# A decoder layer with a mixture of experts: the first four expert tiles chosen and fetched ahead of the last sequences

## The chip, the core and the metric

The kernel runs on one core of a Trainium2 chip. The core's engines run side by side and wait for each other through semaphores: TensorE (PE in the profile) multiplies matrices into PSUM, VectorE (DVE) and ScalarE (ACT) work elementwise, GpSimd (POOL) does elementwise work and issues gathers and scatters, SyncE (SP) issues transfers between HBM and the on-chip SBUF. The metric is the time of one execution in microseconds of the device; lower is better.

## What is computed

```
x: (16 sequences, 256 tokens, 256)
x = x + window_attention(layernorm(x))        # windows of 8 tokens, 16 heads, shifted by 4
x = x + cross_attention(layernorm(x), ctx)    # 16 heads of 64, context of 77 rows
t = layernorm(x)                              # 4096 tokens
top1 = argmax(t @ router_w + router_b)        # one of 8 experts for each token
a, g = split(t @ w1[top1] + b1[top1])         # 256 -> 2 * 1024
x = x + (a * sigmoid(g)) @ w2[top1] + b2[top1]    # 1024 -> 256
```

All data is float32. Each token goes through one expert only, so the tokens are sorted by expert on the chip.

## The kernel before

`decoder_layer` calls `trunk`, which does attention and the router, and then `experts`. Each is a block of its own with one instruction stream for each engine, written in order by hand; at the end of a block every engine waits until the others have finished theirs.

**Trunk.** The 16 sequences are treated one after the other (`turn(g, more)`, four groups `g` of four, `b` is the place within the group, `j` the sequence). Window attention is done for a whole group, one group ahead; in the last group (`more` is False) there is none. For each sequence TensorE computes scores (S0 to S7), values (PV0 to PV7), the output projection (X2a and `output_second`) and, one turn late, the router of the sequence before: turned tokens (XN3), logits (LOG), ranks (RANK). VectorE follows the same items: `head_outputs` takes a PV item out of one of two PSUM buffers, `residual2` adds the residual in two halves with their statistics, `choose` finds the expert, `ranks` and `place` the row of each token in the list of its expert. GpSimd turns the variance into a scale (`norm3`), stores the normalised and the plain tokens to `tokens` in HBM (`store_tokens`), and scatters the token numbers into `ids` in HBM by their rows (`scatter_ids`). SP loads keys and values of the next sequence; ScalarE rounds the keys (`round_keys`) and evaluates exponentials and copies. After sequence 15 the last turn does that sequence's router at once, since no turn follows: `norm3`, XN3., LOG., `choose`, RANK., `place`, `scatter_ids`.

**Experts.** The tokens are cut into 23 tiles: 16 of up to 256 tokens (BIG) and 7 of up to 128. `locate` on VectorE works out from `counts`, the tokens of each expert, which expert each tile belongs to (`tile_ei`, then `located` is 1) and where its token numbers begin (`tile_rowi`, `located` is 2). SP then fetches the expert's weights in three pieces of 1 MB (w1 in two, w2), the token numbers (`load_ids`) and biases; GpSimd gathers the token rows (`gather`), adds the output bias (`bias_x2`) and scatters results (`scatter`).

Matmuls are done in three passes of a rounded format: ScalarE makes the rounded part of weights (`high_part`), tokens (`high_tokens`) and gated values (`gate_high`), VectorE the remainder (`low_part`, which writes over the raw weights, `low_tokens`, `gate_low`). TensorE does `hidden(t, q)` for four quarters q of the 1024 hidden columns, and `down(t, q)`; ScalarE the sigmoid, VectorE the product (`gate`) and the end of the tile (`finish`). The stages of tile t + 1 are interleaved with those of tile t: `tile(t)` on TensorE is hidden 2, down 0, hidden 3, down 1 of tile t, the transposes of tile t + 2's tokens (`turn_tokens`), hidden 0 of tile t + 1, down 2, hidden 1 of t + 1, down 3. On VectorE it is

```
gate(t, 2); low_part(t + 1, 1); gate_low(t, 2); gate(t, 3); low_part(t + 1, 2); gate_low(t, 3)
gate(t + 1, 0); low_tokens(t + 2); gate_low(t + 1, 0); gate(t + 1, 1); finish(t)
low_part(t + 2, 0); gate_low(t + 1, 1)
```

hidden(t, 0) waits for low_part(t, 0), low_part(t, 1) and low_tokens(t); down(t, q) for gate_low(t, q), and down(t, 0) also for finish(t - 1). At the start of the block GpSimd clears `b1r`, the biases' rows of the small tiles, with a memset.

Line numbers in the profile that the text uses: L980 `residual2`, L1018 end of `place`, L1351 end of ranks, L1712 the memset of `b1r`, L1744 the first copy in `locate`, L1803 `low_part`, L1820 `gate`, L1831 `gate_low`, L1901 `high_part`, L1991 `turn_tokens`, L2015 `hidden`.

## Time and profile before

| | |
|---|---|
| median of three runs | 1212.43 us (1211.43 to 1212.61) |
| the profiled execution | 1209.7 us |
| its span, first to last instruction | 1208.0 us |
| TensorE busy | 1085.5 us (90%) |
| VectorE busy | 839.7 us (70%) |
| ScalarE busy | 585.1 us (48%) |
| GpSimd busy | 666.2 us (55%) |
| mean granted TensorE clock | 0.976 |

The page of the profile describes the one profiled execution. A row of a timeline gives the start of an instruction in us from the span's start, its length, the engine, the line of the kernel, the operation, the tile it writes and those it reads, the shape, a count of merged instructions, and in brackets how long the engine was idle before it and what ended that. An engine's instructions overlap a little, so that the distance between two starts is what one costs in a row of them. The granted clock is a share of 2.4 GHz; 0.50 is 1.2 GHz.

### The profile page before, as it was taken

The page shows a single profiled execution, that of the slowest core. Times are in us where ns is not written, and L with a number is a line of the kernel's source. Part 1 is how long each engine was busy: PE and PEld are TensorE (multiplying, and loading weights), DVE is VectorE, ACT ScalarE, POOL GpSimd, SP SyncE. Part 2 cuts the span into 40 slices and gives each one's busy share as a digit, 9 for nine tenths or more (in the row PEclk, how much of TensorE's full clock was granted, in tenths as well). Part 3 has the DMA queues.
Part 4 walks back from the last instruction along what each step waited for, and adds up shares of the span by engine and source line. Part 5 has one row for each costly group of instructions (what it writes and reads, how often), then busy time and mean ns, then how long its engine had stood idle before and what let it go on. Part 6 is the DMA issues. An engine that isn't in the chain of part 4 may idle for free. (4 is left out here: it accounts for less than half of the span.)

```text
span 1208.0 us, 21256 instructions
## 1 busy us (share of the span) xinstructions
PE 1085.5 (90%) x7718; PEld 913.0 (76%) x7718; DVE 839.7 (70%) x1517; ACT 585.1 (48%) x1000; POOL 666.2 (55%) x527
## 2 busy tenths in 40 slices
PE   4999689999899999998999999932999999999997
PEld 2655457778767777776778888832999999999886
DVE  4599446878648877658785454453877877878996
ACT  1254432445514444524545444502766676666673
POOL 6258207758437685548585333243266666764773
PEclk9999899999999999999999999965999999999999
DMA  8533301111121111210111211006767656655781
GB/s 192 150 125 121 105 21 46 44 35 38 33 42 47 40 30 48 45 22 29 30 43 42 50 49 36 22 19 233 265 232 260 214 207 254 254 197 199 272 314 37
DMA packets 94020, 134.09 MB, mean 111 GB/s; under 512 B 40929, under 2 KB 75444, under 8 KB 88029
## 3 DMA queue, kind: packets, MB, share of 16 engines
q1 hardware_dynamic: 78813, 111.68, 28.4%
q0 software_dynamic: 15104, 21.06, 6.2%
q8 instruction: 62, 1.02, 0.4%
q14 instruction: 41, 0.34, 0.1%
HBM read 111.50 MB, written 23.91 MB: 112 GB/s over the span
## 5 line engine op out<-in xcount | busy, mean ns | idle before, releaser
L1803 DVE TENSOR_TENSOR wlow<-wraw,whigh 128x2048 fp32r<-128x2048 f32 x69 | 164.9, 2390 | 5.7 <-ACT whigh L1901 5.6
L2015 PE MATMUL psH<-xhigh,whigh 128*128 128x256 f32 x512 | 146.1, 285 | 2.8 <-DVE wlow L1803 1.4
L1901 ACT ACTIVATE whigh<-wraw 128x2048 fp32r<-128x2048 f32 x69 | 132.5, 1920 | 26.8 <-DMA wraw<-in_L_ffn_w 26.8
L2015 PE MATMUL psH<-xlow,whigh 128*128 128x256 f32 x512 | 144.5, 282 | 0.0
L2015 PE MATMUL psH<-xhigh,wlow 128*128 128x256 f32 x512 | 144.4, 282 | 0.0
L1392 PEld LDWEIGHTS psD<-vo,pT 128*128 128x128 f32 x1024 | 124.8, 193 | 24.2 <-issue 20.5
L1392 PE MATMUL psD<-vo,pT 128*128 128x128 f32 x1024 | 134.9, 279 | 6.9 <-issue 5.2
L1680 POOL TENSOR_TENSOR idle<-e_less 128x1 f32<-128x1 f32 x42 | 56.4, 1343 | 131.6 <-DVE ys L1855 131.3
L746 ACT ACTIVATE pT<-psA 77x512 f32<-77x512 f32 x128 | 76.0, 593 | 71.4 <-PE psA L1374 68.9
L474 POOL TENSOR_TENSOR ve<-mv,eps 128x2 f32<-128x2 f32 x32 | 6.2, 195 | 188.3 <-DVE mv L986 120.2
L702 ACT ACTIVATE o2T<-psA 128x512 f32<-128x512 f32 x64 | 38.2, 597 | 141.8 <-PE psA L1402 141.2
L2015 PEld LDWEIGHTS psH<-xhigh,whigh 128*128 128x128 f32 x512 | 97.6, 191 | 3.6 <-DVE xlow L1809 1.8
L2015 PEld LDWEIGHTS psH<-xhigh,wlow 128*128 128x128 f32 x512 | 97.5, 190 | 0.0
L2015 PEld LDWEIGHTS psH<-xlow,whigh 128*128 128x128 f32 x512 | 97.4, 190 | 0.0
L1917 ACT ACTIVATE sig<-psH,b1s 128x256 f32<-128x256 f32 x128 | 53.8, 472 | 76.2 <-PE psH L2015 76.2
L2048 PE MATMUL psY<-whigh,ghigh 128*128 128x256 f32 x312 | 90.0, 289 | 0.1
L1156 PE MATMUL psW<-wqkv,xnT 128*128 128x512 f32 (+1 forms) x256 | 88.3, 488 | 1.6 <-ACT xnT L609 1.6
L2048 PE MATMUL psY<-wlow,ghigh 128*128 128x256 f32 x312 | 88.2, 283 | 0.0
L2048 PE MATMUL psY<-whigh,glow 128*128 128x256 f32 x312 | 88.0, 282 | 0.0
L1820 DVE SCALAR_TENSOR_TENSOR gated<-psH,b1s,sig 128x256 f32<-128x256 f32 x128 | 56.0, 479 | 41.2 <-ACT sig L1917 41.0
L900 DVE TENSOR_REDUCE nm<-psD 128x4 bf16<-128x308 f32 x128 | 61.2, 478 | 33.5 <-PE psD L1262 29.5
L1706 POOL DMA_INDIRECT out<-ys,ids_now x39 | 70.9, 1817 | 9.2 <-issue 9.0
(269 smaller groups left out, 2904.7 us busy)
## 6 DMA issues: line engine op xcount, KB each, us to landing
wraw<-in_L_ffn_w SPq DMA_DIRECT2D x69, 1024.0 KB, 6.8
tokens<-out_rows POOLq DMA_DIRECT2D x32, 256.0 KB, 6.4
kT<-k_cols SPq DMA_DIRECT2D x16, 308.0 KB, 2.8
vo<-v_rows SPq DMA_DIRECT2D x16, 308.0 KB
xb<-in_x SPq DMA_DIRECT2D x32, 128.0 KB
b2s<-in_L_ffn_b SPq DMA_DIRECT2D x23, 128.0 KB
k_cols<-qT SPq DMA_DIRECT2D x4, 616.0 KB
v_rows<-pT SPq DMA_DIRECT2D x4, 616.0 KB
```

Of the source, the lines that this page charges most:

```text
L746: then(act, nc.scalar.activation(pT[0:CTX, u % 4, :], ps[0:CTX, :], ACT.Exp, scale=D2 ** -0.5), a_done, value)
L900: then(dve, nc.vector.tensor_reduce(nm[:, t, 4 * m:4 * m + 4], ps[:, 0:4 * CTX].rearrange("p (h k) -> p h k", h=4), axis=X, op=ALU.max, ne ...
L1156: ins = mm(dst, xnT[:, c, i, :], wqkv[:, c, cols], start=c == 0, stop=c == KC - 1)
L1392: ins = mm(ps[:, m * P:(m + 1) * P], pT[:, (2 * w + m % 2) % 4, (m // 2) * N + t * P:(m // 2) * N + (t + 1) * P], vo[:, 4 * w + m, :], sta ...
L1680: nc.gpsimd.tensor_tensor(idle[:, i:i + 1], e_less_8[:, 0:1], e_less_8[:, 0:1], ALU.add)
L1706: nc.gpsimd.indirect_dma_start(out=out.rearrange("b n c -> (b n) c"), out_offset=bass.IndirectOffsetOnAxis(ap=ids_now[:, t, half:half + 1] ...
L1803: tt(wlow[k][:, i, :], wraw[k][:, i, :], whigh[par][:, i, :].bitcast(F32), ALU.subtract)\
L1820: ins = nc.vector.scalar_tensor_tensor(gated[:, q % 2, c, :], psH[:, q % 2 * PAIR + c, 0, :], b1s[:, par, q * PAIR + c:q * PAIR + c + 1], ...
L1901: nc.scalar.activation(whigh[par][:, i, :], wraw[k][:, i, :], ACT.Copy).then_inc(w_high[i], 1)
L1917: ins = nc.scalar.activation(sig[:, q % 2, c, :], psH[:, q % 2 * PAIR + c, 1, :], ACT.Sigmoid, bias=b1s[:, t % BDEPTH, k:k + 1])
L2015: ins = mm(psH[:, q % 2 * PAIR + c, part, :], lhs, rhs, start=i == 0, stop=i == len(passes) - 1)
L2048: ins = mm(psY[:, half, 0:C], lhs[:, q, c, half * P:(half + 1) * P], rhs[:, KC, k * C:(k + 1) * C], start=k == 0 and i == 0, stop=k == HC ...
```

## The change

Four full tiles are chosen once 13 sequences have been placed (`choose_early`, on VectorE at the end of the turn of sequence 13, in which sequence 12 is placed). SP fetches the weights of the first two in the next turn, in front of the keys of sequence 15 (`load_early_weights`), and the token numbers of all four behind that sequence's values (`load_early_ids`). GpSimd gathers their tokens in the last turn (`gather_early`). ScalarE rounds the three pieces of tile 0 at the end of its last turn, VectorE splits two of them inside its last turn (`low_early`). The buffers for this lie over those of the window attention, which the last group doesn't use. The memory that both blocks use now (the router's among it) is allocated for both.

The router of sequence 15 leaves the trunk: its steps (`scale_last`, `normalise_last`, `turn_last`, `keep_last`, `logits_of_last`, `choose_last`, `ranks_of_last`, `place_last`, `store_last`, and `scatter_ids` of the last two sequences) stand among the instructions of expert tile 0. `locate` is divided into `count_units`, `share_tiles`, `find_experts` and `find_rows`, for the other 19 tiles, which stand in tiles 0 and 1; it no longer needs the copies of its prefix sums. The ids of tile 4 are loaded when `find_rows` is done, then those of tile 5 and so on. The tiles' number, sizes and arithmetic stay as they are. The diff, cut:

```
+EARLY = 4
+assert all(IS_BIG[:EARLY])
+LATE_BIG, LATE = BIG - EARLY, NT - EARLY
+SLOT_OF = [sum(IS_BIG[:t]) - EARLY if IS_BIG[t] else LATE_BIG + t - sum(IS_BIG[:t]) for t in range(NT)]
+CHOSEN_AT = 13
...
         ident = keep("ident", [P, P])
         identb = keep("identb", [P, P], BF16)
+        with ExitStack() as same:
+            def place(name, shape, dt=F32):
+                return same.enter_context(nc.sbuf_tensor(name, shape, dt))
...
+            wraw = [place(f"wraw{i}", [P, PIECES, HC * C]) for i in range(2)]
+        with ExitStack() as same:
...
+                ("passed_by", [P, EARLY, 1 + E], F32), ("chosen", [P, EARLY, E], F32), ("early_shift", [P, E], F32),
+                ("early_e", [P, EARLY], F32), ("early_row", [P, EARLY], F32),
+                ("early_ei", [P, EARLY], I32), ("early_rowi", [P, EARLY], I32))}
...
+            def load_early_weights():
+
+                sp.wait_ge(early_chosen, 1)
+                for t in range(2):
+                    e = sp.value_load(early_ei[0:1, t:t + 1], min_val=0, max_val=E - 1)
+                    for i in range(KC):
+                        src = w1[bass.ds(e, 1), i * P:(i + 1) * P, :].rearrange("a p n -> p (a n)")
+                        sp.dma_start(wraw[t][:, i, :], src).then_inc(w_in[i][t], 16)
+                    src = w2[bass.ds(e, 1)].rearrange("a (k p) n -> p (a k) n", p=P)
+                    sp.dma_start(wraw[t][:, KC, :].rearrange("p (k n) -> p k n", k=HC), src).then_inc(w_in[KC][t], 16)
...
+            def load_early_ids():
+
+                sp.wait_ge(early_chosen, 2)
+                for i in range(2):
+                    sp.wait_ge(scattered[i], SCATTERED * ((CHOSEN_AT + 1 - i) // 2 + 1))
+                for t in range(EARLY):
+                    row = sp.value_load(early_rowi[0:1, t:t + 1], min_val=0, max_val=E * REGION - ET)
+                    sp.dma_start(ids_now[:, t, :], ids[bass.ds(row, ET), :].rearrange("(p k) a -> p (k a)", k=2))\
+                        .then_inc(ids_in[t], 16)
...
+                    if not more and b == GB - 2:
+                        load_early_weights()
...
+                    if not more and b == GB - 2:
+                        load_early_ids()
...
+            def gather_early():
+
+                for i in range(2):
+                    pool.wait_ge(tokens_stored[i], SCATTERED * ((CHOSEN_AT + 1 - i) // 2 + 1))
+                for t in range(EARLY):
+                    pool.wait_ge(ids_in[t], 16)
+                    for half in range(2):
+                        nc.gpsimd.indirect_dma_start(
+                            out=xs[:, t, half, :], out_offset=None, in_=tokens[0:CHOSEN_AT * N, :],
+                            in_offset=bass.IndirectOffsetOnAxis(ap=ids_now[:, t, half:half + 1], axis=0),
+                            bounds_check=CHOSEN_AT * N - 1, oob_is_err=False).then_inc(xs_in[t], 16)
...
                     if last:
-                        norm3(j)
-                        store_tokens(j, b)
-                        scatter_ids(j - 1, b - 1)
-                        scatter_ids(j, b)
+                        gather_early()
...
                     else:
-                        norm3(j, b)
-                        normed_turned("XN3.", xT3, j, b, last)
+                        for i in range(PIECES):
+                            act.wait_ge(w_in[i][0], 16)
+                            nc.scalar.activation(whigh[0][:, i, :], wraw[0][:, i, :], copy).then_inc(w_high[i], 1)
...
+            def choose_early():
+
+                stt = nc.vector.scalar_tensor_tensor
+                s.done(nc.vector.memset(bound[:], 0.0))
...
+                for k, step in enumerate((1, 2, 4)):
...
+                then(dve, nc.vector.tensor_copy(early_ei[:], early_e[:]), early_chosen, 1)
...
+                then(dve, nc.vector.tensor_copy(early_rowi[:], early_row[:]), early_chosen, 2)
+
+            def low_early(i):
+
+                dve.wait_ge(w_high[i], 1)
+                tt(wlow[0][:, i, :], wraw[0][:, i, :], whigh[0][:, i, :].bitcast(F32), ALU.subtract).then_inc(w_split[i], 1)
...
+                    if last:
+                        low_early(0)
                     residual2(0, g, j, b, last)
...
+                    if last:
+                        low_early(1)
                     residual2(1, g, j, b, last)
...
-                    if last:
-                        logits("LOG.", j, b, last)
-                        choose(j)
-                        ranks("RANK.", j, b, last)
-                        place(j, b, g * 2 + b // 2)
+                    if not more and b == GB - 3:
+                        choose_early()
...
-                    if last:
-                        turn_normed(out_rows[:, b % 2, :, 0:C], "XN3.", j, b, normed3, j + 1, last)
-                        take_a("XN3.", j, b, last)
-                        logits("LOG.", j, b, last)
-                        ranks("RANK.", j, j, b, last)
...
             sp.wait_ge(b1_stored, 32)
-            sp.wait_ge(located, 1)
-            first, second = expert(0), expert(1)
+            for t in range(BDEPTH):
+                load_bias(t, expert(t))
+            third = expert(2)
             for i in range(PIECES):
-                load_piece(0, first, i)
-            sp.wait_ge(located, 2)
-            for i in range(2):
-                sp.wait_ge(scattered[i], SCATTERED * (B // 2 + 1))
-            for t in range(DEPTH):
-                load_ids(t)
-            third = expert(2)
-            sp.wait_ge(rows_cleared, 1)
-            load_bias(0, first)
-            load_bias(1, second)
-            load_bias(2, third)
-            sp.wait_ge(xs_in[0], gathered(0))
-            for i in range(PIECES):
-                load_piece(1, second, i)
-            for i in range(KC):
                 load_piece(2, third, i)
...
-                if exists(t + 4):
+                if exists(t + 4) and t > 0:
                     sp.wait_ge(xs_in[slot], gathered(t))
                     load_ids(t + 4)
-                if exists(t + 2):
-                    e = expert(t + 2)
-                    load_piece(t + 2, e, KC)
+                if exists(t + 2) and t > 1:
+                    load_piece(t + 2, expert(t + 2), KC)
...
                     load_bias(t + 3, later)
+                if t == 0:
+                    load_piece(3, later, KC)
+                    sp.wait_ge(located, 2)
+                    for i in range(2):
+                        sp.wait_ge(scattered[i], SCATTERED * (B // 2 + 1))
+                    load_ids(4)
...
+            scale_last()
+            for i in range(2):
+                for half in range(2):
+
+                    nc.gpsimd.dma_start(ys[0:1, i, half, :], b2[0:1, :]).then_inc(y_stored[i], 16)
+            store_last()
+            scatter_ids(LAST - 1)
+            for t in range(BDEPTH):
+                bias_x2(t, t)
+            scatter_ids(LAST)
             nc.gpsimd.memset(b1r[:], 0.0).then_inc(rows_cleared, 1)
             pool.wait_ge(tokens_stored[0], 32 * (B // 2 + 1))
             pool.wait_ge(tokens_stored[1], 32 * (B // 2 + 1))
-            for t in range(DEPTH):
-                gather(t, t, first=True)
-                if t == 1:
-                    for i in range(2):
-                        for half in range(2):
-
-                            nc.gpsimd.dma_start(ys[0:1, i, half, :], b2[0:1, :]).then_inc(y_stored[i], 16)
...
             def tile(t, slot, par):
-                bias_x2(t, slot)
+                if t >= BDEPTH:
+                    bias_x2(t, slot)
...
-            def locate():
...
+            def count_units():
+
+                s.done(stt(left_counts[:], taken[:], -float(ET), counts[:], ALU.mult, ALU.add))
...
+                s.done(reduce(parts[:, 0], cmp[:, :, 1::2], axis=X, op=ALU.add))
+                s.done(stt(parts[:, 1], parts[:, 0], -2.0, units[:], ALU.mult, ALU.add))
+                s.done(nc.vector.memset(late_bound[:], 0.0))
+                s.done(nc.vector.tensor_copy(late_bound[:, 0, :, 4:4 + E], parts[:]))
+                prefix(slice(0, 2))
+
+            def share_tiles():
...
+                prefix(slice(0, 2))
+
+            def find_experts():
...
                 then(dve, nc.vector.tensor_copy(tile_ei[:], tile_e[:]), located, 1)
...
+            def find_rows():
...
+                    if t == 0 and q == 2:
+                        place_last()
+                    if t == 0 and q == 3:
+                        count_units()
+                    if t == 1 and q == 2:
+                        find_experts()
+                    if t == 1 and q == 3:
+                        find_rows()
                     if exists(t + 1):
                         low_part(t + 1, 1 - par, q - 1)
                     early_low(t, q)
...
+                    if t == 0:
+                        share_tiles()
                     if exists(t + 2):
                         low_tokens(t + 2, par)
...
-            locate()
-            low_part(0, 0, 0)
-            low_part(0, 0, 1)
+            over_experts = [P, 2, E]
...
+            def choose_last():
...
+                then(dve, nc.vector.tensor_copy(onehotb[:], onehot[:]), onehot_ready, LAST + 1)
+
+            def place_last():
+
+                dve.wait_ge(last_ranks, 1)
...
+                then(dve, nc.vector.tensor_copy(rowi[:, LAST % 2], row[:]), routed, LAST + 1)
+
             low_tokens(0, 0)
+            low_part(0, 0, 2)
             dve.wait_ge(bias_in[0], 32)
             gate(0, 0)
-            low_part(0, 0, 2)
             gate_low(0, 0)
             low_tokens(1, 1)
             gate(0, 1)
+            choose_last()
             low_part(1, 1, 0)
             gate_low(0, 1)
...
-            for i in range(KC):
-                high_part(0, 0, i)
+            def normalise_last():
...
+            def keep_last():
+                act.wait_ge(last_turned, 1)
+                nc.scalar.activation(xT3[:].rearrange("p k n -> p (k n)"), psR[:], ACT.Copy).then_inc(last_kept, 1)
+
             high_tokens(0, 0)
-            high_part(0, 0, KC)
+            normalise_last()
             act.wait_ge(h_done, 2)
             sigmoids(0, 0)
             high_tokens(1, 1)
             gate_high(0, 0)
+            keep_last()
             high_part(1, 1, 0)
             sigmoids(0, 1)
             gate_high(0, 1)
...
             def tile(t, slot, par):
                 hidden(t, 2)
                 turn_gated(t, 1)
                 down(t, 0)
+                if t == 0:
+                    ranks_of_last()
                 hidden(t, 3)
                 turn_gated(t, 2)
                 down(t, 1)
...
             turn_tokens(0)
             hidden(0, 0)
             turn_tokens(1)
+            turn_last()
             hidden(0, 1)
+            logits_of_last()
             tiles(tile)
```

`count_units` has 11 instructions (three of them on 256 or 128 elements a partition), `share_tiles` 11, `find_experts` 8, `find_rows` 7, `choose_early` 18, of which a tensor_scalar and two casts.

## Rows read from the trace of the kernel before

**Rows 1.** The page's part 2: tenths of TensorE's busy time in 40 equal slices.
```profile
PE   4999689999899999998999999932999999999997
```

**Rows 2.** TensorE's timeline: start, length, instruction, count, idle time before and what ended it.
```profile
792.70 0.19 PE L1351 MATMUL psD<-onehotb,ones 128*128 128x8 bf16 x2
...
836.93 1.11 PE L1991 MATMUL psT<-ident,xs 128*128 128x128 f32 x4 [34.31 <-DMA xs<-tokens,ids_now]
...
839.45 0.58 PE L2015 MATMUL psH<-xhigh,whigh 128*128 128x256 f32 x1 [1.41 <-DVE xlow L1809]
...
858.40 0.36 PE L2015 MATMUL psH<-xhigh,whigh 128*128 128x256 f32 x1 [1.43 <-DVE wlow L1803]
...
875.96 0.36 PE L2015 MATMUL psH<-xhigh,whigh 128*128 128x256 f32 x1
```

**Rows 3.** VectorE's timeline from the last sequence into the planning.
```profile
792.89 0.42 DVE L980 TENSOR_TENSOR out_rows<-psW,x 128x256 f32<-128x256 f32 x1 [2.02 <-PE psW L1330]
...
795.28 0.17 DVE L1018 CAST rowi<-row 128x2 uint32<-128x2 f32 x1
...
804.78 0.06 DVE L1796 MEMSET seed<- 128x1 f32 x1 [0.85 <-PEq L149]
...
806.25 6.01 DVE L1744 COPY ends<-parts 128x16 f32<-128x16 f32 x1
...
812.30 0.17 DVE L1791 COPY ends<-ends 128x2 f32<-128x2 f32 x1
...
817.04 0.54 DVE L1763 TENSOR_TENSOR passed<-slot_no,ends 128x128 f32<-128x128 f32 x2
```

**Rows 4.** GpSimd's timeline at the seam.
```profile
778.06 1.01 POOL L512 DMA_INDIRECT ids<-id_now,rowi  x1 [0.30 <-issue]
...
806.99 5.24 POOL L1712 MEMSET b1r<- 128x6144 bf16 x1
...
833.12 1.02 POOL L1688 DMA_INDIRECT xs<-tokens,ids_now  x1 [0.31 <-issue]
```

**Rows 5.** ScalarE's timeline at the seam.
```profile
785.36 0.60 ACT L702 ACTIVATE o2T<-psA 128x512 f32<-128x512 f32 x1 [2.04 <-PE psA L1402]
...
824.98 1.91 ACT L1901 ACTIVATE whigh<-wraw 128x2048 fp32r<-128x2048 f32 x1 [26.23 <-DMA wraw<-in_L_ffn_w]
```

**Rows 6.** VectorE's timeline in expert tile 0.
```profile
847.58 2.28 DVE L1803 TENSOR_TENSOR wlow<-wraw,whigh 128x2048 fp32r<-128x2048 f32 x1
849.78 0.68 DVE L1831 TENSOR_TENSOR glow<-gated,ghigh 128x512 fp32r<-128x512 f32 x1
...
850.98 0.86 DVE L1820 SCALAR_TENSOR_TENSOR gated<-psH,b1s,sig 128x256 f32<-128x256 f32 x2
851.77 2.28 DVE L1803 TENSOR_TENSOR wlow<-wraw,whigh 128x2048 fp32r<-128x2048 f32 x1
```

**Rows 7.** Stretches: length, busy time by engine, granted clock, DMA share, GB/s.
```profile
795.00:796.00 1.00, 0.00 (x0) 0.00 (x0) 0.38 (x3) 0.20 (x1) 0.55 (x3) 0.97 0.00 0
...
843.00:844.00 1.00, 1.00 (x8) 1.00 (x7) 0.00 (x0) 0.00 (x0) 0.78 (x1) 0.64 0.96 378
...
850.00:860.00 10.00, 8.57 (x72) 8.36 (x72) 9.57 (x13) 7.50 (x12) 0.00 (x0) 1.00 1.03 393
...
900.00:950.00 50.00, 50.00 (x425) 50.00 (x424) 39.91 (x48) 31.74 (x47) 33.36 (x21) 1.00 0.62 219
```

**Rows 8.** Timelines of four engines in the turn of sequence 14.
```profile
739.09 0.18 DVE L964 RECIPROCAL rden<-psD 128x4 f32<-128x4 f32 x1 [1.45 <-PE psD L1392]
...
739.48 1.27 POOL L467 TENSOR_TENSOR xb<-xb,bproj_b 128x512 f32<-128x512 f32 x1
...
741.54 1.06 PE L1392 MATMUL psD<-vo,pT 128*128 128x128 f32 x8
...
757.89 1.44 ACT L688 ACTIVATE kTb<-kT 64x616 bf16<-64x616 f32 x2
...
760.08 0.60 ACT L694 ACTIVATE qTb<-psA 128x512 bf16<-128x512 f32 x1 [0.74 <-PE psA L1225]
```

More of the change, by code:

```diff
@@ L58 @@
            + ["RANK"])
-A_END, D_END = ["XN3."], ["LOG.", "RANK."]
+A_END, D_END = [], []
 PAIRS = B // 2
@@ L136, in decoder_layer @@
               w1, w2, half_of, tokens, tokens_stored, ids, scattered, ident, identb, counts, e_less_8, tables, xs,
[L137 to L139 removed]
+              b1_cols, b1_rows, b1_stored, k_cols, v_rows, ones, under, router, sems, ahead)
+        experts(nc, w1, w2, b2, out, half_of, tokens, tokens_stored, ids, scattered, ident, counts, e_less_8, tables, xs,
+                b1_cols, b1_rows, b1_stored, ones, router, sems, ahead)
 def trunk(nc, x, ctx_768, w_qkv, b_qkv, w_proj, b_proj, bias_table, Wq, Wk, Wv, Wo, bo, router_w, router_b, b1,
           w1, w2, half_of, tokens, tokens_stored, ids, scattered, ident, identb, counts, e_less_8, tables, xs,
[L144 removed]
+          b1_cols, b1_rows, b1_stored, k_cols, v_rows, ones, under, router, sems, ahead):
     unit_rows, slot_no, slot_row, region_row = tables
+    qkv, xw, tmp1, xnT, wk, wv, wqkv, bqkv_b = under
+    out_rows, xT3, rw, rb_b, st2, mv2, ve2, rs2, nb2, zeros, eps, half_exp, id_all, id_now, upper, lg, best, cand, \
+        first_best, onehot, onehotb, rank, row, rowi = router.values()
+    var3, rstd3, normed3, onehot_ready, routed, id_ready, early_chosen = sems.values()
+    wraw, wlow, whigh, ids_now, w_in, w_high, w_split, ids_in, xs_in, early = ahead
+    taken, filled, bound, passed_by, chosen, early_shift, early_e, early_row, early_ei, early_rowi = early.values()
     x_flat = x.rearrange("b n c -> b (n c)")
@@ L1487, in _, with experts @@
             turn(NG - 1, False)
-def experts(nc, w1, w2, b2, out, tokens, tokens_stored, ids, scattered, ident, counts, e_less_8, tables, xs,
-            b1_cols, b1_rows, b1_stored, ones):
-    DEPTH = 4
+def experts(nc, w1, w2, b2, out, half_of, tokens, tokens_stored, ids, scattered, ident, counts, e_less_8, tables, xs,
+            b1_cols, b1_rows, b1_stored, ones, router, sems, ahead):
+    DEPTH = XDEPTH
     PAIR = 2
     PAIRS_HID = HC // PAIR
-    PIECES = 3
-    WDEPTH = 3
+    LAST = B - 1
     BDEPTH = 3
     unit_rows, slot_no, slot_row, region_row = tables
+    out_rows, xT3, rw, rb_b, st2, mv2, ve2, rs2, nb2, zeros, eps, half_exp, id_all, id_now, upper, lg, best, cand, \
+        first_best, onehot, onehotb, rank, row, rowi = router.values()
+    var3, rstd3, normed3, onehot_ready, routed, id_ready, early_chosen = sems.values()
+    wraw, wlow, whigh, ids_now, w_in, w_high, w_split, ids_in, xs_in, early = ahead
+    taken, filled, bound, passed_by, chosen, early_shift, early_e, early_row, early_ei, early_rowi = early.values()
     with ExitStack() as st:
@@ L1759, in locate @@
-                last = summed(0)
-                for kind, slots in ((0, slice(0, BIG)), (1, slice(BIG, NT))):
+                s.done(nc.vector.tensor_copy(late_bound[:, 0, :, 4:4 + E], tiles_of[:]))
+                prefix(slice(0, 2))
+            def find_experts():
+                s.done(nc.vector.memset(passed[:], 0.0))
+                for kind, slots in ((0, slice(0, LATE_BIG)), (1, slice(LATE_BIG, LATE))):
                     n = slots.stop - slots.start
-                    s.done(tt(passed[:, slots], slot_no[:, slots].unsqueeze(2).to_broadcast([P, n, E]),
-                              ends[:, last, kind, :].unsqueeze(1).to_broadcast([P, n, E]), ALU.is_ge))
```

265 lines of the change are left out of this document (165 added, 100 removed).

## The prediction

> **What bounds the kernel now.** I read the page first, the tenths of TensorE in 40 slices: nine or more in nearly all, except at the start and in two slices near two thirds of the way, where the sequences end and the expert tiles begin [rows 1]. So nearly all of the time is TensorE's own work; only that hole is worth a change of order. Next the timeline of TensorE through the hole: its last useful instruction of the sequences, the ranks of sequence 14, ends at 792.70 + 0.19 = 792.9 us, and the first hidden matmul of expert tile 0 starts at 839.45; the wait of 34.31 us in the middle is put down to the gathered tokens [rows 2]. That is 46.55 us with nothing in it but the router of sequence 15 and eight transposes.
>
> Then VectorE and GpSimd in the same stretch, to see what fills it. It is one chain, link behind link: residual and statistics of sequence 15 from 792.89 on, its router, 0.85 us for the change of blocks, the planning of all 23 tiles from 804.78 on [rows 3]; then weights and ids by DMA, the gathers, and 839.45. One planning step stands out: a copy of 16 numbers took 6.01 us where the next one took 0.17 us [rows 3]; it ended at 812.26, as GpSimd's memset of b1r did, 806.99 + 5.24 = 812.23 us [rows 4]. ScalarE had nothing to do for 26.23 us until the first weights landed [rows 5].
>
> Last the table of stretches, for a steady tile: from 900 to 950 us TensorE is busy for 50.00 of 50 us and VectorE for 39.91, at a granted clock of 1.00 [rows 7]. Tile 1's first hidden matmul starts at 858.40 and tile 2's at 875.96 [rows 2], 17.56 us apart: VectorE has 20%, 3.5 us, to spare per tile.
>
> **What goes: the hole.** In the changed kernel tile 0's weights are split and its tokens gathered before the sequences end, so that from the hole only this remains. ScalarE is free at 785.36 + 0.60 = 786.0 and rounds the first piece in 1.91 us [rows 5], to 787.9. VectorE splits it in 2.2 us, as wlow takes from start to next start [rows 6], to 790.1. The first residual and the logits of sequence 14 are its second-half stretch (792.89 to 795.45, 2.56 us [rows 3]) without six small instructions and an aggregate, about 1.15: 791.3. Choosing the experts of 14 is six small instructions at 0.205 us (in the planning, 23 of them from 812.30 to 817.04 [rows 3]): 792.5. The split of piece two ends at 794.7, and those 2.56 us again end the block for VectorE at 797.3. The block change adds 0.85, and from TensorE's first transpose of tokens to its first hidden matmul it is 839.45 - 836.93 = 2.5 us [rows 2]. Tile 0 starts at 800.7 instead of 839.45 us: **38.7 us** less; the new hole is 7.8 us. GpSimd isn't later: it is free at 778.06 + 1.01 = 779.1, and eight gathers of 1.02 + 0.31 [rows 4] fill 11 us, to 790.
>
> The clock changes nothing here. It is granted at 0.97 in 795 to 796 us, 3 us after TensorE stopped, and is on its way back (0.64) in 843 to 844 us, 4 us into tile 0 [rows 7]. In the new order TensorE stops for longer than those 3 us too, so tile 0 begins at the low level (1.2 GHz) in both, and pays the same.
>
> **What is added in the last group: 1.7 us.** `choose_early` is 18 small VectorE instructions behind the placing of sequence 12. VectorE waits for 1.45 us there, until 739.09 [rows 8]; from 737.64 on, sixteen at 0.205 us and two small memsets are 3.5 us, to 741.1. The first two outputs are read 2 us late, and TensorE's third, at 741.54 [rows 8], needs the buffer of the first, which is free 0.6 us after VectorE returns, at 741.8: 0.25 us of stall. That is the lower bound. If its scalar operation and casts wait for GpSimd as the copy did, they wait for the bias, 739.48 + 1.27 [rows 8], and for the tokens' store behind it, to 743.0: 2.1 us. I take 1.2, half way: the nearest row, the copy, is of another kind of instruction. TensorE has no reserve here, so it is paid in full.
>
> The six weight loads (6.3 MB) enter SP's queue near 740.9 and move at the 393 GB/s of 850 to 860 us [rows 7], until 757. The keys of sequence 15 stand behind them in the queue and land near 759; ScalarE read them at 757.89 and was idle for 0.74 us behind that [rows 8]. I take 0.5 us (bounds 0 and 2). What hides the rest is TensorE's own work on two sequences; without it the loads would cost their 16 us.
>
> **What is added in tiles 0 and 1: 8.1 us.** The router of sequence 15 and the planning of the other 19 tiles go into VectorE's queue. On TensorE the transposes, logits and ranks are 17 short instructions, under 3 us, in front of matmuls which then wait for VectorE anyway; so VectorE's queue decides. Count from the first hidden matmul. Gate(0,1) comes at 12.1 (850.98 - 839.45 = 11.5 before [rows 6], plus 0.6 for `keep_last` on ScalarE). From there its inputs are ready first, up to the second split of tile 2, which tile 2's first hidden matmul waits for. In between lie five splits of 2.2, six gates of 0.79, and five gate_lows, a token split and a finish of 0.60 (a gate_low and a token split fill 849.78 to 850.98 [rows 6]): 19.9 us. To them come `choose_last` 1.45 (seven small), `place_last` 1.2 (six), `count_units` 2.9 (eight small, and the three wide ones that with a small one fill 804.78 to 806.25 [rows 3]), `share_tiles` 2.25 (eleven) and `find_experts` 1.9 (eight, some wider): 9.7 us. That gives 41.7, with 0.3 for the signal 42.0, against 875.96 - 839.45 = 36.5 [rows 2]: 5.5 us late. `find_rows`, behind it, is covered by TensorE's run.
>
> The lock: GpSimd's memset now follows `scatter_ids(15)`, which needs `place_last` (18.9) and then 3 us; it runs from 22 to 27. The copy in `count_units` comes due at 24.5. If it waits as the 6.01 us copy did [rows 3], that adds 2.6 us, and gate_low(0,3), `finish` and all behind them are late. Bounds 0 and 2.6; I take 2.6, since the one row of a copy under that memset shows it: 8.1 us.
>
> The Trainium skill, page "SBUF — State Buffer", section "Who interferes with whom", says that VectorE and GpSimd share a port pair under an exclusive lock, which copies, casts and tensor_scalar can need. The 6.01 us copy agrees. By that rule `choose_early` would pay its full 2.1 us, and the time would be 1184.4 instead of 1183.5 us.
>
> The planning instructions that go give nothing beyond the hole. SP's bias loads and the third tile's weights (3.1 MB, 8 us at that rate) start with the block and land near 12 us into tile 0; ScalarE wants them after tile 1 has begun, past 20.
>
> **Sum.** 38.7 - 1.2 - 0.5 - 8.1 = 28.9 us. The profiled execution took 1209.7 us (1208.0 of it the span), so 1180.8. It is 2.7 us below the median of the runs, 1212.43; from that I take the same: **1183.5 us**.
>
> **Rivals.** (a) VectorE's 3.5 idle us per tile swallow the new work, and only the 1.7 us are paid: 37.0 less, 1175.4. For it speaks the 20% that is free; against it that tile 1 already waited 1.43 us for a split [rows 2].
> (b) The fifth tile's tokens are late. Their ids wait for `find_rows`, done near 47.6; issue and landing take 3, two gathers and their flight 8, so near 59, and TensorE turns them at 61.6, after tile 2's second down pass. If tile 4's weights, issued right behind the ids, go first, 8 us at 393 GB/s, they are 5 us late: 1188.5. The margin of 3 us speaks against it, SP's single queue for it.
> (c) The early fetch isn't early: gathers behind ids behind weights hold GpSimd beyond VectorE's 797.3, and each us goes onto the time; at 10 us, 1193.5. Against it, the ids are asked for after 750 and used after 779.
> (d) The other side, slower: TensorE waits several times in tiles 0 and 1, and the clock, which fell 3 us after it stopped [rows 7], stays at the low level or returns to it. A tile at 0.50 costs up to 17.5 us more; from 2.1 such tiles on the 37 us are gone, and three give 1228. Against it, the waits are single and under 3 us each.
>
> **How the numbers follow.** The forecast, 1183.5, has a chance of 0.62; its unknown costs put it between 1179.5 (0.25 in the last group, no lock) and 1186 (4.1 there, the lock). (a) has 0.14, (b) 0.13, (c) 0.08, (d) 0.03. The range, 1177 to 1193, takes in the forecast and (b), and leaves out (d), most of (a) and half of (c), under 0.2. A difference of 0.2%, 2.4 us, is about what a measurement of this kernel can tell from no change. All but (d) and an extreme (c) are faster by more: 0.95 faster, 0.02 within, 0.03 slower.
>
> **What would show it.** No TensorE wait above 10 us at the seam, and a first hidden matmul 7 to 9 us behind the last rank; VectorE, not GpSimd, last into the block change; in tile 0 a long copy in `count_units` under the memset; tile 2's first hidden matmul 42 to 45 us behind tile 0's, and 17.5 us a tile from tile 3 on; the last group longer by 1 to 3 us. It would be wrong if the tokens of tile 4 show as a wait of TensorE, if the granted clock stays low after tile 0, or if tile 0's weights arrive after 786 us.

## The result, and the profile after

The changed kernel takes 1199.2 us (median of five runs, 1198.0 to 1201.5) where the kernel before took 1211.4 (1206.8 to 1212.6). The ratio is 0.9906, 95% interval [0.9883, 0.9929]. The forecast was 1183.5 us in a range of 1177 to 1193; of the 28.9 us that were to go, 12.2 went. The profiled execution of the changed kernel took 1199.18 us, 1197.5 of it the span. Two executions in a far slower state, one of run 8 below (1791.2 us) and one of the kernel before, timed beside runs 5 to 8 (2622.7 us), are left out of all figures.

The page's part 2 first: tenths of TensorE's busy time in 40 slices, and the clock granted to it. The 3 and 2 of [rows 1] are gone; a 7 in the 28th slice (808 to 838 us) is what is left of the hole, and the 7 behind it lies in the waits of tiles 0 and 1. But in the 26th, 748 to 778 us, where there was a nine, TensorE has a 6 and its clock an 8.

```profile
PE   4999689999999999999989998697799999999997
...
PEclk9999899999999999999999999898999999999999
```

TensorE's timeline, in the form of [rows 2], with the two new waits of the last group ahead of the seam:

```profile
745.87 1.46 PE L1474 MATMUL psD<-vo,pT 128*128 128x128 f32 x8 [2.23 <-DVE o L1017]
...
777.87 0.67 PE L1344 MATMUL psD<-kTb,qTb 128*128 128x154 bf16 x4 [10.93 <-ACT kTb L739]
...
811.01 0.19 PE L1433 MATMUL psD<-onehotb,ones 128*128 128x8 bf16 x2
...
816.10 1.09 PE L2145 MATMUL psT<-ident,xs 128*128 128x128 f32 x4 [4.90 <-PEq L200]
...
818.60 0.58 PE L2169 MATMUL psH<-xhigh,whigh 128*128 128x256 f32 x1 [1.41 <-DVE xlow L1917]
...
865.81 0.36 PE L2169 MATMUL psH<-xhigh,whigh 128*128 128x256 f32 x1 [1.63 <-DVE wlow L1911]
```

The last ranks end at 811.20 instead of 792.89: 18.3 us late. The hole from there to the first hidden matmul is 7.40 us instead of 46.55: 39.15 won. Tile 2 starts 47.21 us behind tile 0 instead of 36.51: 10.7 lost. 39.15 - 18.3 - 10.7 = 10.15, and the spans differ by 10.5. Of the 18.3, 1.94 were there before the changed turns began: the first output matmul of sequence 14 starts at 737.85 us in the kernel before and at 739.79 here; in the runs below it lies anywhere between 736.6 and 741.2, so such a difference is between executions and not the change's. The rest, 16.4, belongs to the two waits above and to the clock after them. So below, a stretch is counted from that matmul ("the start").

VectorE and GpSimd in the same places, as in [rows 3], [rows 4] and [rows 8]: the choice of the experts beside GpSimd's bias, the block change, the copy beside the memset.

```profile
740.37 2.35 DVE L1081 TENSOR_TENSOR bound<-bound 128x8 f32<-128x8 f32 x3
742.75 0.17 DVE L1083 TENSOR_SCALAR bound<-bound 128x8 f32<-128x8 f32 x1
...
743.40 0.17 DVE L1087 CAST early_ei<-early_e 128x4 int32<-128x4 f32 x1
...
744.88 0.17 DVE L1094 CAST early_rowi<-early_row 128x4 int32<-128x4 f32 x1
...
816.13 0.06 DVE L1904 MEMSET seed<- 128x1 f32 x1 [0.63 <-PEq L200]
...
843.25 5.15 DVE L1863 COPY late_bound<-parts 128x16 f32<-128x16 f32 x1
```

```profile
741.42 1.28 POOL L509 TENSOR_TENSOR xb<-xb,bproj_b 128x512 f32<-128x512 f32 x1
...
743.27 1.54 POOL L563 DMA_DIRECT2D tokens<-out_rows  x2 [0.30 <-POOL idle L561]
...
745.57 1.10 POOL L554 DMA_INDIRECT ids<-id_now,rowi  x1 [0.30 <-POOL idle L552]
746.98 1.00 POOL L554 DMA_INDIRECT ids<-id_now,rowi  x1 [0.30 <-issue]
...
843.13 5.24 POOL L1827 MEMSET b1r<- 128x6144 bf16 x1
```

SP's own queue (start and length of an issue) and what ScalarE, the reader of the keys, waited for:

```profile
744.61 1.93 SPq L405 DMA_DIRECT2D wraw<-in_L_ffn_w  x2
746.72 2.04 SPq L407 DMA_DIRECT2D wraw<-in_L_ffn_w  x1
749.85 3.99 SPq L405 DMA_DIRECT2D wraw<-in_L_ffn_w  x2
754.03 8.02 SPq L407 DMA_DIRECT2D wraw<-in_L_ffn_w  x1
762.09 6.51 SPq L349 DMA_DIRECT2D kT<-k_cols  x1
```

```profile
775.69 1.45 ACT L739 ACTIVATE kTb<-kT 64x616 bf16<-64x616 f32 x2 [11.71 <-DMA kT<-k_cols]
```

Issuing one transfer took 8.02 us, and issuing the keys 6.51, where the first two together took 1.93. The table of stretches (columns as in [rows 7]: the last three are the granted clock, the DMA share and GB/s) shows how the transfers moved meanwhile, and how the clock went with the waits:

```profile
746.00:748.00 2.00, 2.00 (x13) 2.00 (x14) 0.93 (x3) 0.00 (x0) 1.68 (x2) 0.63 0.71 203
...
754.00:756.00 2.00, 2.00 (x19) 1.87 (x18) 0.94 (x3) 0.60 (x1) 0.00 (x0) 1.00 1.03 108
756.00:758.00 2.00, 2.00 (x13) 1.77 (x12) 0.85 (x3) 0.00 (x0) 0.00 (x0) 1.00 0.78 123
758.00:760.00 2.00, 2.00 (x11) 1.77 (x11) 1.44 (x6) 0.60 (x1) 0.31 (x2) 1.00 0.64 131
...
764.00:766.00 2.00, 2.00 (x18) 2.00 (x18) 0.54 (x1) 0.00 (x0) 0.00 (x0) 1.00 1.02 383
...
772.00:774.00 2.00, 0.00 (x0) 0.00 (x0) 0.00 (x0) 0.00 (x0) 0.00 (x0) 0.50 0.72 173
```

From 754 to 760 us the weights moved at 108 to 131 GB/s, not at the 393 of [rows 7], and at 383 again behind that. The granted clock, 1.00 before, was at 0.63 behind TensorE's wait of 2.23 us and at 0.50, its lower level (1.2 GHz), in the wait of 10.93.

### The profile page after: what moved, and what is told of

Its sections match the earlier page's. It is cut to its first block and busy times, and to the rows that moved or that the text cites. A ratio compares the mean times of both kernels' runs of the same rounds, so it can differ in the third digit from the quotient of the medians.

```text
span 1197.5 us, 21267 instructions
## 1 busy us (share of the span) xinstructions
PE 1089.4 (91%) x7718; PEld 915.6 (76%) x7718; DVE 843.7 (70%) x1527; ACT 584.8 (49%) x1000; POOL 666.9 (56%) x527
## 5 line engine op out<-in xcount | busy, mean ns | idle before, releaser
L1911 DVE TENSOR_TENSOR wlow<-wraw,whigh 128x2048 fp32r<-128x2048 f32 x67 | 160.5, 2395 | 0.2
L2044 ACT ACTIVATE whigh<-wraw 128x2048 fp32r<-128x2048 f32 x66 | 126.8, 1921 | 0.0
L1448 PE MATMUL psA<-qT,kT 64*77 64x256 f32 x512 | 75.7, 390 | 0.0
```

Of the source, the lines that this page charges most:

```text
L1448: mm(ps[0:CTX, i * N:(i + 1) * N], kT[rows, 2 * w + i, :], qT[rows, 2 * w + i, :], start=True, stop=False)
L1911: tt(wlow[k][:, i, :], wraw[k][:, i, :], whigh[par][:, i, :].bitcast(F32), ALU.subtract)\
L2044: nc.scalar.activation(whigh[par][:, i, :], wraw[k][:, i, :], ACT.Copy).then_inc(w_high[i], 1)
```

## The experiments

Each run is an edit of the changed kernel (1199.2 us) and was timed in rounds beside the kernel before; ratios are to that kernel.

**1. The keys' place.** The six weight transfers go behind the keys in SP's program:

```diff
-                    if not more and b == GB - 2:
-                        load_early_weights()
...
                         load_keys(j + 1)
+                        if not more and b == GB - 2:
+                            load_early_weights()
```

> Against the changed kernel, SP issues the key transfer of the last sequence ahead of the six expert weight transfers, nothing else moves. Theory Q (the keys were late because they stood in SP's queue behind 3 MB of weights, and that is most of the missed gain): the 10.9 us wait of TensorE for the key cast goes, the first score block of the last sequence starts near 767 us instead of 777.9, its softmax maxima follow, and the time falls from 1199.2 to about 1187 (1185 to 1190); the 4 us of the expert choice on VectorE now show, since no wait behind them swallows them. Rival D (the keys are late because the tokens, ids and weights share the 16 DMA engines, in whatever order they are issued): the wait stays above 6 us and the time is 1194 to 1199. Rival L (the gain is given back because the weights now land too late for ScalarE's split in the last turn): the wait goes, but a hole of the same size opens at the seam, 1197 to 1200.

Measured: 1186.7 us, ratio 0.9806 [0.9791, 0.9821]. TensorE's wait for the key cast is gone, and the only new one is 0.4 us for the values of sequence 15. Theory Q holds: 12.5 us.

**2. The choice in idle stretches.** `choose_early` is cut behind `early_ei` into `choose_experts` and `choose_rows`, which now follow the second and the fourth head output (`u` is 1 and 3) of the turn of sequence 14:

```diff
                         head_outputs(u, j, b, last)
+                        if not more and b == GB - 2 and u == 1:
+                            choose_experts()
+                        if not more and b == GB - 2 and u == 3:
+                            choose_rows()
...
-                    if not more and b == GB - 3:
-                        choose_early()
```

> Against the changed kernel, the expert choice is cut in two and put behind the second and the fourth head output of the turn of sequence 14, where VectorE idled 2.08 and 1.67 us in the kernel before. Theory Q: the keys come late anyway, set by SP's queue from the moment the choice is done (744 us), so the 4 us that the choice cost TensorE earlier are swallowed by the wait for the keys: the early stall goes, the wait for the key cast grows from 10.9 to about 15 us, and the time stays within 2 us of 1199.2 (it may be later by as much as the choice itself is later, 1 to 2 us). Rival C (the stall of the choice adds to the wait for the keys): 1194 to 1196.

Measured: 1199.8 us, 0.9916 [0.9901, 0.9931]: nothing. The stall of 2.23 us went, and the wait for the keys grew from 10.9 to 16.1 us. TensorE's waits, as us in total, times, longest:

```profile
PE psD L1350 <- ACT kTb L739: 16.1, 1, 16.1
```

**3. The memset.** GpSimd clears b1r, which only the small tiles read, in its fourth tile (`t` is 3), behind the gather that it issues there:

```diff
             scatter_ids(LAST)
-            nc.gpsimd.memset(b1r[:], 0.0).then_inc(rows_cleared, 1)
...
                     gather(t + 4, slot)
+                if t == 3:
+                    nc.gpsimd.memset(b1r[:], 0.0).then_inc(rows_cleared, 1)
```

> Against the changed kernel, GpSimd's memset of the bias rows goes from ahead of the first tile's result to behind the gather of the fourth tile. Theory P (the 5.15 us copy of VectorE in the first tile stood still for this memset, and the late tile 1 and 2 come from it and the queue of new work): the copy takes 0.2 us, the first block of tile 2 starts 2.6 to 5 us earlier, and the time is 1194 to 1197. Rival N (VectorE's queue sets the first two tiles whatever the copy costs, or the memset takes the same from the work it now meets): the copy is short, and the time is 1198 to 1200.

Measured: 1193.3 us, 0.9854 [0.9835, 0.9872]: 5.9 us. VectorE's timeline in tile 0 has the copy at its own size, and tile 2 starts 861.22 - 818.98 = 42.24 us behind tile 0, not 47.21:

```profile
843.63 0.17 DVE L1864 COPY late_bound<-parts 128x16 f32<-128x16 f32 x1
```

**4. The three edits together.**

> All three edits together. If the losses are the keys' place (12), the choice's stall (4) and the memset (2.6 to 5), and nothing else takes their place: 1199.2 - 12.3 - 4.1 - 2.6 to 5.0 = 1178 to 1180. If the queue of new VectorE work in the first two tiles alone sets their end: 1182 to 1184. If weights or ids that are now issued later become the next wait at the seam: above 1186.

Measured: 1185.1 us, 0.9794 [0.9778, 0.9810], not 1178 to 1180. TensorE's waits name a new one: the values of sequence 15, which the first edit had left behind the weights.

```profile
PE psD L1480 <- DMA vo<-v_rows: 5.1, 1, 5.1
```

**5 to 7. The values first as well.** `load_early_weights()` now stands behind `load_values(j + 1)`, just ahead of `load_early_ids()`; in run 6 the cut choice of run 2 is added, in run 7 the late memset too.

> Against the run with the keys first (1186.7), the value transfer of the last sequence also goes ahead of the weights; choice and memset stay as in the changed kernel. TensorE did not wait for the values there, since the choice's stall of 4 us came ahead of them: 1185 to 1188, no wait for keys or values. If the weights or ids, now issued last, come too late for ScalarE's split or GpSimd's gather at the seam, a wait opens there: above 1189.

> The run before it with the choice cut in two in VectorE's idle stretches. With nothing left behind it that can swallow its stall, the choice's cost on TensorE's path shows by itself: 4 us earlier if it was 4.1 us as the traces of before and after give (1182 to 1184), 1.2 us if it is what the prediction took, 0 if a next transfer takes its place (1185 to 1188).

> The run before it with the memset late as well. The memset alone took 5.9 us from the changed kernel; if the four losses are now all separate, 1199.2 - 12.5 - 4 - 5.9 = 1177 (1175.5 to 1179.5), with no wait for values (5.1 us in the run of the three edits) on TensorE. If the values were not what held that run at 1185, it stays above 1183.

Measured: 1186.1 (0.9805 [0.9788, 0.9821]), 1181.9 (0.9777 [0.9760, 0.9793]) and 1176.6 us (0.9727 [0.9711, 0.9743]). So the choice cost 4.2 us, which run 2 could not show, and the memset 5.3. Run 7 is the fastest version: 34 us less than the kernel before. In its TensorE timeline tile 0 starts at 800.30 and tile 2 42.64 us later, without the memset:

```profile
800.30 0.58 PE L2175 MATMUL psH<-xhigh,whigh 128*128 128x256 f32 x1 [1.41 <-DVE xlow L1923]
...
842.94 0.36 PE L2175 MATMUL psH<-xhigh,whigh 128*128 128x256 f32 x1 [1.69 <-DVE wlow L1917]
```

**8. Another queue for the keys.** The weights stay first on SP; ScalarE issues the keys:

```diff
+                        if not more and b == GB - 2 and u == 7:
+                            nc.scalar.dma_start(kT[:], k_cols[bass.ds(j + 1, 1)]
+                                .rearrange("a p (u k) -> (a p) u k", u=CH)).then_inc(k_in, 16)
```

> The changed kernel with only the key transfer of the last sequence issued by ScalarE, behind its eighth exponential of sequence 14 (about 752.5 us), while SP's six weight transfers run as before. Theory Q (keys late by their place in one queue): they land 8 to 11 us after their issue as in the kernel before, the key cast comes by 764, the wait for it goes, and the time is 1186 to 1189. Rival D (the transfers share the 16 DMA engines, so any order gives the keys only a share): they land 15 us or more after their issue, the wait stays at 4 us or more, and the time is 1190 to 1197.

Measured: 1182.3 to 1187.3 us in five runs, 0.9803 [0.9784, 0.9822]. The keys landed 12.3 us after their issue, a little over the 8 to 11 expected (11.1 in the kernel before), with SP's six weight transfers under way; ScalarE's own queue and its reading of them:

```profile
747.76 0.34 ACTq L801 DMA_DIRECT2D kT<-k_cols  x1
...
760.09 1.46 ACT L740 ACTIVATE kTb<-kT 64x616 bf16<-64x616 f32 x2 [0.85 <-DMA kT<-k_cols]
```

So it is the place in one queue, not the sharing of the DMA engines, that made them late in the changed kernel. The Trainium skill, "DMA: Bandwidth & Descriptors", section "Issuing engines are not separate DMA queues", has transfers of different engines run on the same 16 DMA engines and interleave; that agrees: they came neither undisturbed nor last.

**9. Half of the choice.** As run 6, but `choose_experts` at its old place and only `choose_rows` in an idle stretch.

> Keys and values first, as in the run at 1186.1; of the choice only its second half (seven instructions, 1.5 us) moves behind the fourth head output, its first half stays at the end of the turn of sequence 13 with the 2.35 us row in it. It lies between the run with the whole choice there (1186.1) and the one with it in two idle stretches (1181.9), whose difference is 4.2 us. If the cost is TensorE's wait alone (2.2 us with the whole choice, less 1.5 us here): about 0.7 to 1 us, 1182.5 to 1183. If the fall of the clock behind the wait carries the larger part and comes with the shorter wait too: 2 to 3 us, 1184 to 1185.

Measured: 1183.8 us, 0.9777 [0.9764, 0.9790]: by the medians 2.0 us behind run 6, between the two expectations; the ratios, each to its own rounds, are the same. The traces separate it: from the start to the rounding of sequence 15's x (`x_high`) it is 19.30 us in run 6, 20.29 here and 23.35 in run 5. So 1.0 us is the choice's, and 0.97 us of the rest lay ahead of the start. With the whole choice TensorE waited 2.23 us and the clock fell; here it waited 0.75 and the clock stayed. Stretches of run 5, then of run 9:

```profile
746.00:748.00 2.00, 2.00 (x14) 2.00 (x12) 0.69 (x3) 0.13 (x1) 1.36 (x2) 0.57 0.49 97
748.00:750.00 2.00, 2.00 (x11) 1.64 (x12) 0.38 (x2) 0.47 (x1) 0.00 (x0) 0.57 0.30 80
```

```profile
746.00:748.00 2.00, 2.00 (x19) 1.36 (x19) 1.29 (x6) 0.47 (x2) 1.25 (x2) 1.00 0.49 99
748.00:750.00 2.00, 2.00 (x20) 2.00 (x20) 1.17 (x6) 1.55 (x3) 0.00 (x0) 1.00 0.51 97
```

Four us at 0.57 are 1.7 us lost; with the wait of 2.23 that is 3.9 of the 4.05 that lie between 23.35 and 19.30. Run 8's trace shows the clock's part by itself: there too TensorE waited 2.23 us for the choice, but the clock stayed at 1.00, and the same stretch took 21.76 us, 1.6 less than in run 5. So a wait of 2.23 us does not always bring the clock down; why it stayed there isn't shown.

**10. Half of the weights ahead.** Three pieces (tile 0's) ahead of the keys, three behind the values: 3.1 of the 6.3 MB stay ahead (the expectations here and of run 1 name half of these sizes).

> The changed kernel with three of the six weight transfers ahead of the keys (those of the first tile) and three behind the values. If what the keys wait for is the bytes ahead of them in their queue: 1.5 MB instead of 3, moved by about 757 us, the keys land by 763, before TensorE has need of them, and the time is that of the keys ahead of all weights, 1185.5 to 1188. If any weights ahead of the keys hold them, or SP's blocked issue does: a wait of 3 to 8 us for the key cast stays, and the time is 1190 to 1195.

Measured: 1188.5 us, 0.9817 [0.9804, 0.9831], half a us over the first range. The keys' wait is 1.2 us instead of 10.9: what counts is how many bytes stand ahead, and not that some do.

**11 to 14. The slow stretch.** The weights' slow six us lie behind GpSimd's token store and ids scatter. In the kernel before too the transfers of that turn ran slowest there, at 57 and 23 GB/s from 749 to 753 us, though at a DMA share of 0.22 and 0.23, so that there may have been little to move. Run 11 moves both behind GpSimd's small operations of the turn, the weights staying ahead of the keys:

```diff
-                    if not more:
+                    if not more and b != GB - 2:
                         settle(g, b)
...
                         norm2(j + 1)
+                    if not more and b == GB - 2:
+                        settle(g, b)
```

> The changed kernel with the token store and the ids scatter that GpSimd issues at 743 to 748 us in the turn of sequence 14 moved behind its small operations at 760 us; everything else, the weights ahead of the keys too, as it was. In the kernel before and the changed one the transfers ran slowest (23 to 131 GB/s) in the 8 us behind that scatter. Theory S (the store and the scatter slow the queue that the weights and the keys are in): the weights move at 330 GB/s or more from 750 to 758, the keys land 4 to 6 us earlier, and the time is 1193 to 1196, unless the moved store now slows the keys themselves. Rival W (the slow stretch belongs to the weight transfers, whatever else runs): it stays where it is, 108 to 131 GB/s at 754 to 760, and the time stays at 1198 to 1200.

Measured: 1186.9 us, 0.9795 [0.9781, 0.9808], more than theory S asked for. The weights moved at 398 and 442 GB/s where they had moved at 108 and 123, and the keys were there almost in time, although they still stood behind 6.3 MB. Stretches, then ScalarE:

```profile
754.00:756.00 2.00, 2.00 (x20) 1.90 (x19) 1.22 (x4) 0.24 (x2) 0.00 (x0) 1.00 1.09 398
756.00:758.00 2.00, 2.00 (x14) 1.85 (x13) 0.61 (x2) 0.49 (x1) 0.00 (x0) 1.00 1.06 442
```

```profile
765.92 1.46 ACT L741 ACTIVATE kTb<-kT 64x616 bf16<-64x616 f32 x2 [1.15 <-DMA kT<-k_cols]
```

Runs 12 and 13 move one of the two each; run 14 adds the edit of run 11 to run 7.

> The changed kernel with only the token store (two transfers of 256 KB) moved behind GpSimd's small operations at 760 us; the ids scatter stays at its place, now at 743 us. If it is the store that slows the queue of the weights: they move at 330 GB/s or more at 750 to 758, the wait for the key cast is under 2 us, and the time is 1186 to 1188. If it is the scatter: the slow stretch stays, the wait is 9 to 11 us, 1198 to 1200. If each takes a share: 1190 to 1195.

> The changed kernel with only the ids scatter (two indirect transfers of 128 rows of 8 bytes) moved behind GpSimd's small operations at 760 us; the token store stays at 743 us. If it is the scatter that slows the queue of the weights: they move at 330 GB/s or more at 750 to 758, the wait for the key cast is under 2 us, and the time is 1186 to 1188. If it is the store: the slow stretch stays, 1198 to 1200. If each takes a share: 1190 to 1195.

> Keys and values first, choice in the idle stretches, memset late (1176.6), and the store and the scatter of sequence 14's turn behind 760 us as well. If the slow queue costs nothing once nothing on the path stands behind it: 1175.5 to 1178. If the moved store and scatter now meet the weights and make them late for ScalarE's split, or GpSimd's gather late: above 1180. If the keys and values land sooner and that still buys something: under 1175.

Measured: store late 1199.2 us, 0.9908 [0.9893, 0.9924]; scatter late 1195.6, 0.9884 [0.9869, 0.9899]; all with both late 1177.3, 0.9729 [0.9716, 0.9742]. With the store away, the scatter, now issued at 741 to 744, takes the slow stretch along to 744 to 748. A second one follows from 754 to 758: the trace has the packets of GpSimd's queue in two lots, 32 before 751 us and 32 from 751 to 754, one behind the other as the scatter's two transfers are, and the store is issued only at 759.53. GpSimd's timeline and the stretches of run 12:

```profile
742.61 0.96 POOL L554 DMA_INDIRECT ids<-id_now,rowi  x1 [0.30 <-issue]
```

```profile
744.00:746.00 2.00, 2.00 (x12) 2.00 (x12) 0.77 (x3) 0.00 (x0) 0.00 (x0) 0.53 0.46 29
746.00:748.00 2.00, 2.00 (x13) 1.77 (x14) 0.16 (x1) 0.60 (x1) 0.00 (x0) 0.61 0.58 33
...
754.00:756.00 2.00, 2.00 (x13) 1.75 (x12) 0.89 (x3) 0.00 (x0) 0.00 (x0) 1.00 1.31 228
756.00:758.00 2.00, 2.00 (x11) 1.77 (x10) 1.25 (x6) 0.60 (x1) 0.50 (x2) 1.00 0.74 168
```

With the scatter away there is no slow stretch from 748 to 762; where it is then issued, from 761.26 on, the last weights, the keys and the values are under way, and the rate falls to 113 GB/s. Stretches of run 13:

```profile
754.00:756.00 2.00, 2.00 (x17) 1.90 (x15) 1.09 (x4) 0.60 (x1) 0.00 (x0) 1.00 0.98 333
756.00:758.00 2.00, 2.00 (x13) 1.77 (x12) 0.90 (x2) 0.50 (x1) 0.00 (x0) 1.00 1.03 415
...
766.00:768.00 2.00, 0.22 (x2) 0.01 (x1) 0.00 (x0) 0.00 (x0) 0.00 (x0) 1.00 0.53 113
```

So it is the scatter that slows the transfers of SP's queue: the slow stretch went when the scatter went (run 13) and moved when it moved (run 12). From the first weight issue to the landed keys it is 31.1 us in the changed kernel, 32.5 with the store late, 25.8 with the scatter late and 20.6 with both late. Run 13's time lies in none of its three ranges: TensorE still waited 5.6 us for the key cast. Its keys were met by the scatter and its weights by the store, so the store's share isn't separated. Once the keys and values go first, none of this reaches TensorE: run 14 is run 7 within 0.7 us.

## Why the prediction was wrong

**The hole: right.** 7.40 us, forecast 7.8. VectorE came last into the block change (its last cast ended at 815.50, GpSimd's last gather at 809.48), and from the first transpose of tokens to tile 0 it was 2.50 us, as taken from [rows 2]. The granted clock was at 0.50 when tile 0 began in both kernels, as the prediction took it.

**The keys: the step that failed.** It read "move at the 393 GB/s of 850 to 860 us, until 757. The keys of sequence 15 stand behind them in the queue and land near 759", and took 0.5 us, bounds 0 and 2. The queue was seen; its speed was taken from a stretch [rows 7] in which no ids scatter runs, while GpSimd issues one 1 us after SP's first weights (at 744.61, not near 740.9, as the choice was late). The keys landed at 775.7. From the start to the first maxima block it is 38.08 us, against 26.98 in run 5: 11.1 us of wait. Of the 16.4 - 4.05 = 12.3 us that are left for the keys, 1.2 stay for what followed: 33.3 us from that block to the last rank instead of 32.1, with the clock at 0.50 as TensorE came out of this wait. At full speed the term holds: in run 11, with the keys still last, that stretch is 27.60, 0.6 us more. Two things had to meet, the place and the slow queue; taking away either gave 12.3 to 13.1 us. The term should have been bounded with the scatter's own stretch, which the trace of before shows, not with the best one.

**The choice: 4.2 instead of 1.2,** over its bound of 2.1. The step had "its scalar operation and casts" wait for GpSimd; three tensor_tensors of two SBUF operands waited instead, 2.35 us where they take 0.57 in an idle stretch, and ended at 742.72, as GpSimd's bias did (742.70). The Trainium skill, "SBUF — State Buffer", section "Who interferes with whom", says that a VectorE instruction with two SBUF inputs contends with a GpSimd instruction that reads SBUF: these rows agree. The scalar operation and the casts came behind the bias, so no run tests them there; the first cast stands within the issue of the tokens' store (743.27 to 744.81) and took its 0.17 us all the same. What the step left out is the clock: VectorE returned 5.26 us behind the start, forecast 3.25; TensorE waited 2.23 us, the clock fell behind that, and 1.7 us came from it. The falling clock of rival (d) was real, in another place and not for whole tiles.

**Tiles 0 and 1: the queue right, the lock half.** Without the memset tile 2 starts 42.24 (run 3) or 42.64 us (run 7) behind tile 0, forecast 42.0: the queue of new work cost 5.7 to 6.1 us, forecast 5.5, and rival (a) falls. The copy stood still for 5.15 us, forecast 2.6 more than its 0.17. VectorE came to it 24.65 us behind the first hidden matmul, forecast 24.5; but the memset began at 24.53, forecast 22, so the copy met all of it and not its second half. The cost was 5.0 in the trace, 5.9 and 5.3 by the runs. TensorE waited 4.51 us at once for what the copy had held up, against the "under 3 us each" that speaks against rival (d), and the clock was at 0.79 and 0.78 in the 8 us from 850 us on; in run 7 this wait is gone. TensorE's waits in the changed kernel:

```profile
PE psY L2202 <- DVE glow L1939: 4.5, 1, 4.5
```

**Rivals (b) and (c)** did not occur: behind tile 2 no wait for tokens shows, and VectorE was last at the seam.

**The sum.** 39.15 won, less 12.3, 4.05 and 10.7, is 12.1; less the 1.94 ahead of the start it is 10.15 us of the span's 10.5. The direction and the seam were right; three costs of 0.5, 1.2 and 2.6 us were 12.3, 4.2 and 5.0, all too small in the same sense, and the first alone was 11.8 of the 16.7 us that were missing.

## What to carry to other kernels

A prefetch that is put early into a queue can be paid by the next small transfer in that queue: count the bytes ahead of it, at the rate of that very stretch, with the scatters that run there, and put what the path needs next first. A wait hides what lies ahead of it: run 2 gained nothing until the keys were moved, then the same edit gained 4.2 us, and taking one wait away bared another (run 4). So undo several suspects together and in steps before calling one of them free.

## What the runs showed of the hardware

Two indirect scatters by GpSimd, 128 rows of 4 bytes each, brought transfers in another engine's queue down from about 390 to between 108 and 131 GB/s for 6 us in the changed kernel, and to 29 and 33 for 4 us in run 12. The Trainium skill, "DMA: Bandwidth & Descriptors", section "Specifications", puts 512 B as the least transfer for line rate, with a read-modify-write below it. The scatter's rows lie far below that, but how fast they moved, and why they hold up the packets of another queue, no run here shows.

SP was held for 8.02 us by the issue of a single transfer, the sixth of 1 MB in a row; in run 11, where the transfers moved at full rate, the same issue took 1.78. What comes behind such an issue in its program is late by that too. And GpSimd's memset, which took 5.24 us, held a copy of 16 numbers for nearly all of it, 5.15 us.
